# Keys of the last cross attention, computed in level 1's attention and kept in DRAM

## The diff under test

A new helper makes the keys of tile t of the last attention in level 1's attention, in two halves of 512 columns through the bank `p_film` that the FiLM step uses too; ScalarE copies each half to SBUF and SyncE stores it in DRAM. The Toeplitz loads are issued five per tile between the stores. The last attention loads each tile's keys into one of three buffers; its queries and scores run two tiles ahead, and ScalarE copies both halves of the turned probabilities.

```diff
                     if has(t, -3):
+                        pe.wait_ge(keys.kept, 2 * t)
                         film.on_tensor(pe, p_film, t - 3)
                     if has(t, -1):
                         values(t - 1)
                         weigh(t - 1)
+                    if t == 0:
+                        pe.wait_ge(film.spread_ready, 2)
+                    if has(t, -3):
+                        pe.wait_ge(film.by_token_ready, t - 2)
+                    keys.on_tensor(pe, t)
...
                 tiles(pe, body)
+                pe.wait_ge(keys.kept, 2 * NT)
                 film.on_tensor(pe, p_film, NT - 3)
                 values(NT - 1)
                 film.on_tensor(pe, p_film, NT - 2)
...
+                    keys.on_scalar(act, t)
...
                 toeplitz.on_sync(sp, lags)
+                for t in range(NT):
+                    toeplitz.load_on_sync(sp, range(t * 5, min((t + 1) * 5, S)))
+                    keys.on_sync(sp, t)
+                for stored in keys.stored:
+                    sp.wait_ge(stored, 16 * NT)
...
+class KeysAhead:
+
+
+    def __init__(self, core, s, bank):
+        self.core, self.bank = core, bank
+        self.half = [s.sb(f"keys_half{u}", [P, CH]) for u in range(2)]
+        self.made, self.kept = s.sems_of("keys_made keys_kept")
+        self.stored = [s.sem(f"keys_stored{u}") for u in range(2)]
+
+    def on_tensor(self, pe, t):
+        core = self.core
+        if t == 0:
+            pe.wait_ge(core.pack_loaded["l3x"], 16)
+        for n in (2 * t, 2 * t + 1):
+            if n:
+                pe.wait_ge(self.kept, n)
+            for j in range(TC):
+                at = (n % 2) * CH + j * P
+                last = pe.matmul(self.bank[:, j * P:(j + 1) * P], core.w("l3x", "Wk", DC)[:, at:at + P],
+                                 core.ctxT[0:DC, t * P:(t + 1) * P], start=True, stop=True)
+            last.then_inc(self.made, 1)
+
+    def on_scalar(self, act, t):
+        for n in (2 * t, 2 * t + 1):
+            act.wait_ge(self.made, n + 1)
+            if n >= 2:
+                act.wait_ge(self.stored[n % 2], 16 * (n // 2))
+            act.copy(self.half[n % 2][:], self.bank[:]).then_inc(self.kept, 1)
+
+    def on_sync(self, sp, t):
+        for n in (2 * t, 2 * t + 1):
+            sp.wait_ge(self.kept, n + 1)
+            sp.dma_start(self.core.last_keys[t, :, (n % 2) * CH:(n % 2 + 1) * CH], self.half[n % 2][:]).then_inc(self.stored[n % 2], 16)
...
-        for m in range(S):
+
+    def load_on_sync(self, sp, rows):
+        for m in rows:
             src = self.lags[S - m:2 * S - m, :].rearrange("n d -> (n d)").partition_broadcast(2)
             sp.dma_start(self.matrix[m:P:S].rearrange("p n d -> p (n d)"), src).then_inc(self.loaded[m % self.GROUPS], 16)
...
-                def keys(t):
+                def queries(t):
+                    pe.wait_ge(xnT_ready, t + 1)
                     for half in range(2):
                         if t:
                             pe.wait_ge(qT_ready, 2 * t - 1 + half)
                         for j in range(half * HALF, (half + 1) * HALF):
-                            last = pe.matmul(p_qk[:, j, :], w("Wk", DC)[:, j * P:(j + 1) * P],
-                                             core.ctxT[0:DC, t * P:(t + 1) * P], start=True, stop=True)
-                        last.then_inc(k_done, 1)
-
-                def queries(t):
-                    pe.wait_ge(xnT_ready, t + 1)
-                    for half in range(2):
-                        pe.wait_ge(kT_ready, 2 * t + 1 + half)
-                        for j in range(half * HALF, (half + 1) * HALF):
                             last = pe.matmul(p_qk[:, j, :], w("Wq")[:, j * P:(j + 1) * P], xnT[:], start=True, stop=True)
                         last.then_inc(q_done, 1)
 
                 def scores(t):
+                    pe.wait_ge(k_loaded[t % KEYS], 16 * (t // KEYS + 1))
                     pe.wait_ge(qT_ready, 2 * t + 2)
...
                 def turn_probs(t):
                     pe.wait_ge(probs_ready, t + 1)
-                    if t + 2 < NT:
-                        pe.wait_ge(xnT_ready, t + 3)
-                    for half in (1, 0):
-                        if half == 0 and t:
-                            pe.wait_ge(x_done, t)
+                    for half in range(2):
+                        if half == 0 and t > 1:
+                            pe.wait_ge(x_done, t - 1)
+                        if half == 1:
+                            pe.wait_ge(xnT_ready, min(t + 3, NT))
                         for j in range(half * HALF, (half + 1) * HALF):
                             last = pe.transpose(p_t[:, j, :], Pn[:, j, :, :].rearrange("p a k -> p (a k)"), core.ident[:])
...
                 def output(t):
                     pe.wait_ge(oT_ready, t + 1)
+                    pe.wait_ge(PT_ready, min(2 * t + 3, 2 * NT))
+                    if t == NT - 1:
+                        pe.wait_ge(x_done, t)
...
-                keys(0)
                 turn_input(0)
                 queries(0)
+                turn_input(1)
                 scores(0)
-                turn_input(1)
-                keys(1)
+                queries(1)
+                turn_input(2)
+                scores(1)
                 for t in range(NT):
-                    if t + 1 < NT:
-                        queries(t + 1)
+                    turn_probs(t)
                     if t + 2 < NT:
-                        turn_input(t + 2)
+                        queries(t + 2)
                     if t:
                         output(t - 1)
-                    if t + 1 < NT:
-                        scores(t + 1)
-                    turn_probs(t)
                     if t + 2 < NT:
-                        keys(t + 2)
+                        scores(t + 2)
                     heads(t)
+                    if t + 3 < NT:
+                        turn_input(t + 3)
                 output(NT - 1)
+
+            @block.sync
+            def _(sp):
+                for t in range(NT):
+                    if t >= KEYS:
+                        sp.wait_ge(s_done, t - KEYS + 1)
+                    sp.dma_start(kT[t % KEYS][:].rearrange("p j n -> p (j n)"), core.last_keys[t]).then_inc(k_loaded[t % KEYS], 16)
...
                 def probs(t):
-                    act.wait_ge(turned, 2 * t + 2)
-                    act.copy(PT[:, 0:HALF, :], p_t[:, 0:HALF, :]).then_inc(PT_ready, 1)
+                    if t:
+                        act.wait_ge(pv_done, t)
+                    for half in range(2):
+                        js = slice(half * HALF, (half + 1) * HALF)
+                        act.wait_ge(turned, 2 * t + 1 + half)
+                        act.copy(PT[:, js, :], p_t[:, js, :]).then_inc(PT_ready, 1)
...
-                keys(0)
                 inputs(0)
                 queries(0)
                 inputs(1)
-                keys(1)
                 exps(0)
+                queries(1)
+                inputs(2)
                 for t in range(NT):
-                    if t + 1 < NT:
-                        queries(t + 1)
-                    if t + 2 < NT:
-                        inputs(t + 2)
                     probs(t)
-                    if t + 2 < NT:
-                        keys(t + 2)
                     if t + 1 < NT:
                         exps(t + 1)
+                    if t + 2 < NT:
+                        queries(t + 2)
+                    if t > TC + 1 and t % TC == 1:
+                        ahead.magic(act, t // TC - 2)
+                    if t + 3 < NT:
+                        inputs(t + 3)
                     heads(t)
-                    if t > TC and t % TC == 0:
-                        ahead.magic(act, t // TC - 2)
                 ahead.magic(act, NC - 2)
...
+                normalized(0)
                 for t in range(NT):
-                    normalized(t)
+                    if t + 1 < NT:
+                        normalized(t + 1)
...
-                def probs(t):
-                    dve.wait_ge(turned, 2 * t + 1)
-                    if t:
-                        dve.wait_ge(pv_done, t)
-                    dve.tensor_copy(PT[:, HALF:J, :], p_t[:, HALF:J, :]).then_inc(PT_ready, 1)
...
+                normed(2)
                 maximum(0)
                 shift(0)
-                normed(2)
                 totals(0)
                 for t in range(NT):
+                    if t + 1 < NT:
+                        maximum(t + 1)
+                        shift(t + 1)
+                    if t > 1:
+                        stats_of(t - 2)
+                    if t + 3 < NT:
+                        normed(t + 3)
+                    if t > 1:
+                        moments(t - 2)
+                    if t + 1 < NT:
+                        totals(t + 1)
                     if t > TC:
                         rounded_input(t)
                     if t:
                         output(t - 1)
-                    if t + 1 < NT:
```

(26 more changed lines are left out.)

## What the kernel has to compute

```python
def _L3_xattn_ref(x, context, w_q, w_k, w_v, w_o, b_o):   # 16 heads of 64
    q = (x @ w_q).reshape(B, Sq, HEADS, DIM_HEAD).transpose(0, 2, 1, 3)
    k = (context @ w_k).reshape(B, Skv, HEADS, DIM_HEAD).transpose(0, 2, 1, 3)
    v = (context @ w_v).reshape(B, Skv, HEADS, DIM_HEAD).transpose(0, 2, 1, 3)
    sim = jnp.einsum('bhid,bhjd->bhij', q, k) * SCALE
    attn = jax.nn.softmax(sim, axis=-1)
    out = jnp.einsum('bhij,bhjd->bhid', attn, v)
    return out.transpose(0, 2, 1, 3).reshape(B, Sq, INNER) @ w_o + b_o
...
x = x + _L1_xattn_ref(_layernorm(x, axis=-1), ctx_768, mask_BxS_bf1, mask_BxS2_bf1, ...)
...
x = x + _L3_xattn_ref(_layernorm(x, axis=-1), ctx_768, ...)
```

## Where the time went without the edit

| | us |
|---|---|
| median of 3 runs | 1068.74 (1065.59 to 1069.27) |
| profiled execution, its own time | 1069.37 |
| its span | 1067.4 |
| PE / DVE / ACT / POOL busy | 735.4 / 737.8 / 446.7 / 371.9 |

### One profiled run, no edit

How to read it: one execution, slowest core, us unless ns; L and a number is a source line. 1 busy time by engine, 2 the same in 40 slices (tenths; PEclk the granted TensorE clock), 3 DMA queues, 4 the chain that set the end, 5 groups by cost and what they waited for, 6 DMA issues and landing times. The chain is left out here.

```text
span 1067.4 us, 21735 instructions
## 1 busy us (share of the span) xinstructions
PE 735.4 (69%) x7915; PEld 532.9 (50%) x7915; DVE 737.8 (69%) x2340; ACT 446.7 (42%) x855; POOL 371.9 (35%) x471
## 2 busy tenths in 40 slices
PE   4788499366665749346499967785978999972242
PEld 2565244245554636323389724522568988860121
DVE  4799658789997356655478645667434699877885
ACT  3788452143332335222023334363524554533452
POOL 3554599523334231027344400001002223231553
PEclk9999799655555869655699967996978999985555
DMA  8600000011100032011544320000000000000000
GB/s 289 226 2 2 1 1 1 0 47 55 56 8 1 2 65 34 1 43 50 157 162 149 106 75 1 1 1 1 0 2 2 2 3 3 3 2 0 10 10 20
DMA packets 23419, 42.56 MB, mean 40 GB/s; under 512 B 2658, under 2 KB 13507, under 8 KB 22580
## 3 DMA queue, kind: packets, MB, share of 16 engines
q1 hardware_dynamic: 21044, 36.50, 10.2%
q0 software_dynamic: 2272, 4.69, 1.4%
HBM read 22.56 MB, written 8.40 MB: 29 GB/s over the span
## 5 line engine op out<-in xcount | busy, mean ns | idle before, releaser
L3160 POOL TENSOR_TENSOR l3x_probs<-l3x_E,l3x_inv 128x1024 f32<-128x1024 f32 x16 | 32.3, 2018 | 149.2 <-DVE l3x_inv L3202 149.2
L2108 POOL DMA_INDIRECT moe_replies<-l1gb_inbox x39 | 37.7, 967 | 58.0 <-DVE l1gb_inbox L2257 53.4
L2208 ACT ACTIVATE l1gb_hidden<-l1gb_hidden 128x512 f32<-128x512 f32 x39 | 24.6, 631 | 76.1 <-DVE l1gb_hidden L2243 70.4
L2154 PE MATMUL l1gb_p_h<-l1gb_xT,l1gb_w_now 128*128 128x128 f32 x312 | 44.6, 288 | 7.4 <-issue 5.0
L688 POOL TENSOR_TENSOR l0x_kspread<-l0x_kT,l0x_groupmask 128x512 f32<-128x512 f32 x32 | 32.7, 1042 | 40.9 <-ACT l0x_kT L612 40.8
L971 PE MATMUL l0f_p_h<-l0f_hpad,l0f_taps 128*128 128x512 f32 x96 | 43.2, 596 | 3.4 <-DVE l0f_hpad L1033 3.4
L2154 PEld LDWEIGHTS l1gb_p_h<-l1gb_xT,l1gb_w_now 128*128 128x128 f32 x312 | 39.5, 198 | 11.6 <-issue 8.4
L2163 PE MATMUL l1gb_p_y<-params_l1w,l1gb_hidden 128*128 x312 | 41.1, 275 | 0.7 <-ACT l1gb_hidden L2208 0.7
L2243 DVE TENSOR_TENSOR l1gb_hidden<-l1gb_p_h,params_l1g 128x512 f32<-128x512 f32 x39 | 26.8, 688 | 20.3 <-issue 11.9
L3488 POOL TENSOR_TENSOR l3fb_h_a<-l3fb_h_a,l3fb_h_big 128x512 f32<-128x512 f32 x16 | 20.8, 1321 | 54.5 <-ACT l3fb_h_big L3482 54.5
L2104 POOL DMA_INDIRECT moe_slots<-l1g_rows,l1g_slot_of x32 | 34.9, 1090 | 10.0 <-issue 10.0
(11 more groups left out here) (716 smaller groups left out, 2377.4 us busy)
## 6 DMA issues: line engine op xcount, KB each, us to landing
l1gb_w_now<-params_l1w SPq DMA_DIRECT2D x39, 256.0 KB, 2.3
params_l1w<-in_l1w SPq DMA_DIRECT2D x2, 2048.0 KB, 12.3
l_toeplitz<-s4d_lags SPq DMA_DIRECT2D x64, 64.0 KB
moe_slots<-l1f_blank SPq DMA_DIRECT2D x1, 2535.0 KB, 14.2
l1gb_inbox<-moe_slots SPq DMA_DIRECT2D x9, 260.0 KB, 5.6
params_l3x<-in_l3x SPq DMA_DIRECT2D x1, 2048.0 KB, 22.4
l1g_rows<-moe_replies SPq DMA_DIRECT2D x8, 256.0 KB, 5.1
params_l2x<-in_l2x SPq DMA_DIRECT2D x1, 1028.5 KB, 16.2
```

The costliest lines, as they stand in the source:

```text
L2108: pool.indirect_dma_start(moe.replies[:, :], bass.IndirectOffsetOnAxis(inbox[:, j, D:D + 1].bitcast(I32), 0), outbox[:, j, :], None).then_ ...
L2154: last = pe.matmul(p_h[j % 2][:, k * P:(k + 1) * P], w1_now[j % AHEAD][:, k * P:(k + 1) * P], xT[j % 2][:], start=True, stop=True)
L3160: pool.tensor_tensor(Pn[:], E[:], wide(inv[:].rearrange("p a j -> p j a").unsqueeze(3), [P, J, 2, S]), ALU.mult)\
```

## Expected

TensorE's serial path at half clock was to become the bound in level 1's attention: 1068.7 + 57 there - 21 in the last cross attention = 1105 us; predicted 1103 us, range 1048 to 1116, slower 0.68.

## On the chip

Change in run time: +4.0%.

The changed kernel takes 1110.82 us (median of 4 runs, 1108.97 to 1113.43) beside 1067.89 us of the kernel before in the same session: ratio 1.0405, 95% interval 1.0382 to 1.0428. It is slower by 43 us. In the profiled executions the span grows from 1067.4 to 1111.7 us.

The account below looks back on a forecast made before the run.

Parts of the forecast that it names:

- the rival: Level 1's attention: added matmuls lift the clock to 1.00, VectorE stays the bound, kernel about 1050 us; faster given 0.28.
- The price of the passes and of the wait: Level 1's attention, TensorE per tile: 7.3 us plus 3.4 to 4.1 for key passes and about 0.9 waiting, 11.7 us.
- The clock: Level 1's attention: waits keep TensorE from running solidly, so its granted clock stays at 0.50 (1.2 GHz).
- The sum in level 1's attention: Level 1's attention: 15 tiles lose about 3.8 us each, +57 us.
- The last attention: Last cross attention: about 5 tiles gain 2 us, 11 gain 0.7, first keys' removal about 3; 21 us gained.

## Review

### Why the prediction was right

The main cause: the 16 key passes per tile were put on the serial path of TensorE in level 1's attention, which runs at half clock. A tile went from 7.90 us, set by VectorE, to 11.75 us, set by TensorE. With this part of the change alone the kernel took 1131.57 us, 63.9 us more than before; with the new last attention alone it took 1046.99 us, 20.7 us less. The whole took 1110.82 us, 43 us more than before. The sum in the prediction gave 1105 us, and 1103 was forecast. The range, 1048 to 1116 us, took in the rival's time as well, so that the time lies in it says little; what the prediction is worth shows in its terms.

**The price of the passes and of the wait.** Forecast: a path of 7.3 us on TensorE as it was, 3.4 to 4.1 us more for the passes at half clock, and 0.9 us for a wait on ScalarE's copy between the two halves of the keys, 7.3 + 4.4 = 11.7 us per tile. (The rows named for the 7.3, 286.81 to 293.96, give 7.15; what is missing is the hand-over from the queries' copy to the next scores, 0.14 us in the changed kernel.) Measured: the first half's eight passes take 1.71 us, the wait 2.59 - 1.71 = 0.88 and the second half 1.87 (295.76 to 297.63), 4.46 us together, and the rest of the tile 7.29. With three quarters of these matmuls left out, but both copies and both stores kept, the tile took 9.18 us, shorter by 2.57 us, which is just the time of the 12 passes left out (0.214 us each). So TensorE's path is the bound, and not the copies or the stores.

**The clock.** Forecast: the stage stays at 0.50, 1.2 GHz, because the waits keep TensorE from running solidly. It stayed there, from 232 to 406 us. The reason is not borne out. With the wait between the halves filled by extra matmuls the stage was busier, 83% in place of 77%, and in the profiled run the clock was still 0.50. With the second half of the keys in another PSUM bank, which removes that wait, it did rise in part of the stage. Both of these kernels show a run of matmuls without a listed gap from the weighted values (`p_c`) through the keys to the next projection. In the filled one the second half's eight passes take 1.87 us from their start to the next matmul's, as they do behind the wait in the changed kernel, where eight take 1.71 otherwise. Whether that is what held the clock down is open, so the right forecast of the clock is in part luck.

**The sum in level 1's attention.** Forecast: 15 x 3.8 = 57 us. GpSimd normalizes each tile's probabilities once, and these instructions mark the tiles; from the first mark to the last it is 180.96 us in place of 118.36, 62.6 more. The middle of the stage is as forecast: 11 steps of 3.85 us more, 42.3. The first three steps are longer by 9.2 together, some 2 us less than three usual ones. The last is longer by 11.05, and here a term was left out: the last keys stand ahead of the last FiLM steps on TensorE, GpSimd's last normalization stands behind those, and VectorE has nothing left to do meanwhile. That end is the mis-sized term, some 7 us more than a usual step costs.

**The last attention.** Forecast: about 5 tiles x 2 us, 11 x 0.7, and 3 at the start, 21 us; measured 20.7 with this part alone. The terms fell otherwise, and that their sum came out is in part luck. In the changed kernel the usual steps ahead of the rounding work (VectorE's work for the stage behind) go from 8.98 to 6.98 us as forecast, the two first ones and the one before the rounding gain 2.7 to 3.6, and from the first scores to the first mark it is 6.5 us in place of 9.5. The nine steps with rounding work gain only 4.4 us together, 0.5 each, where VectorE works 9.34 of 10 us. And 4.1 us go back at the end (last mark to the first step of the next stage on VectorE, 16.8 us before and 20.9 after): a part of the rounding of 4.0 us, which stood ahead of the last softmax, now stands behind it.

**The rival.** It was said that a lifted clock would leave VectorE the bound, at about 1050 us. The mechanism is real: with the second half of the keys in another bank, tiles at a granted 1.00 took 7.90 us, and the shortest run of that kernel took 1054.15 us. In the changed order the clock does not rise. Where one solid burst of extra matmuls lifted it, it held for about one tile only.

**What stays open.** What in TensorE's running lifts the clock with the second bank but not with the wait filled. And the second bank's runs are too far apart (1054.15 to 1084.83 us) to say whether it is faster than the kernel before (ratio 0.9944, 0.9881 to 1.0008).

The Trainium skill, page "TensorE: Matmul & The Clock Gate", section "A second HAM failure mode: psum-queue depth-cycling", tells of a kernel whose TensorE idles briefly between groups as it goes round its PSUM banks, and whose clock goes back and forth. The trace with the second bank agrees: 0.50 from 240 to 244 us and 1.00 from 248 to 260, then 0.72 on average from 260 to 272 and 1.00 again from 272 to 284. The trace with the wait filled shows no such change, 0.50 throughout.

### What to carry to other kernels

Work moved into a stage with an idle engine is not free. Count that engine's serial round with its waits (here 7.3 of 7.9 us although it was only 65% busy), at the clock that the stage is granted: each moved pass cost 0.214 us here, where one at the full clock took 0.112. Look at the stage's end too, where nothing covers the moved work. And a stage that loses work on the full engine gains until the next engine is full: 2.0 us per tile here while VectorE had room, 0.5 where it had none.

### What the runs showed of the hardware

A burst of solid matmuls lifted the granted clock from 0.50 to 1.00, and it fell back at about 276 us although TensorE had worked 5.20 of the 8 us before and no pause listed there was longer than 0.90 us. With the second half of the keys in another bank the time of one program varied from 1054.15 to 1084.83 us along with the mean clock (0.813 to 0.773), on one core.

The Trainium skill, page "TensorE: Matmul & The Clock Gate", section "Part 1: The HAM clock gate", names two states of the clock, 1.2 and 2.4 GHz. The traces agree, with 0.50 and 1.00 in whole stretches; values between are the means of stretches in which it changes (0.52, 0.82, 0.96).
